# A graph network's node sums on one core: edges of the parts moved, limits judged in the tail, front reordered, one group of nodes finished on ScalarE

## What was changed

- The parts begin at steps 0, 98, 196, 278, 336, 374 instead of 0, 100, 204, 284, 340, 375; `FULL` and the lists of units follow. The last unit of part 3 goes from step 380 to 379, the first of part 4 from step 384 to 382; 11 units of part 4 stand in the last block of steps and 3 in the one before, where 14 stood in the last.
- The limits are no longer judged between the steps and the tail, but in two pieces as events of the tail, at k = 6 and k = 10, each ahead of the `add_sums` there.
- `make_bias` goes from before the first split to behind the first one-hot of step 0; ScalarE's `attention(0)` and `scale_rows(0)` go ahead of the tanh of step 1.
- Group 2 is shifted and scaled by ScalarE in 14 operations with a column of scales and one of biases (-mean/deviation, a small product on VectorE), behind the squares of group 3; GpSimd leaves out `L675` and `L659` for it, and waits with group 6's `y` until ScalarE has read group 2's.
- The guard is one operation, `(den <= 0) + den`.

```diff
-STARTS = (0, 100, 204, 284, 340, 375)
+STARTS = (0, 98, 196, 278, 336, 374)
-FULL = (384, 384, 288, 160, 96, 0)
+FULL = (352, 352, 288, 192, 96, 0)
-UNITS = {13: ((0, 3, 8, 16),), 14: ((0, 6, 0, 16),), 21: ((0, 4, 0, 11),), 26: ((1, 3, 8, 16),), 27: ((1, 6, 0, 16),), 34: ((1, 4, 0, 11),),
-         36: ((2, 4, 8, 16),), 37: ((2, 7, 0, 16),), 41: ((2, 7, 0, 16),), 42: ((2, 7, 0, 16),),
-         43: ((3, 6, 8, 16),), 44: ((3, 12, 0, 16),), 45: ((3, 12, 0, 16),), 46: ((3, 12, 0, 16),), 47: ((3, 7, 0, 9),),
-         48: ((4, 14, 0, 14),)}
+UNITS = {13: ((0, 4, 4, 16),), 14: ((0, 6, 0, 16),), 21: ((0, 3, 0, 8),), 25: ((1, 3, 8, 16),), 26: ((1, 6, 0, 16),), 33: ((1, 4, 0, 11),),
+         35: ((2, 2, 12, 16),), 36: ((2, 8, 0, 16),), 40: ((2, 7, 0, 16),), 41: ((2, 7, 0, 16),), 42: ((2, 1, 0, 2),),
+         43: ((3, 11, 0, 16),), 44: ((3, 11, 0, 16),), 45: ((3, 11, 0, 16),), 46: ((3, 11, 0, 16),), 47: ((3, 5, 0, 7), (4, 3, 12, 16)),
+         48: ((4, 11, 0, 14),)}
-LOOPS = {3: (9, None, 0, ((1, 10),)), 15: (6, 0, 6, ((2, 15),)), 28: (6, 1, 6, ((3, 14),)), 38: (3, 2, 8, ((4, 28), (5, 28)))}
+LOOPS = {3: (9, None, 0, ((1, 10),)), 15: (6, 0, 6, ((2, 15),)), 27: (6, 1, 6, ((3, 14),)), 37: (3, 2, 8, ((4, 28), (5, 28)))}
...
+                    if f in ON_SCALAR:
+                        continue
                     pool.wait_ge(mean_ready, f + len(FINISH) * again + 1)
...
+                if isinstance(s, int) and s == 1:
+                    act.wait_ge(low_ready, 1)
+                    attention(0, 0, 0)
+                    scale_rows(0, 0)
                 if last:
                     attention(s - 2, v, h)
...
+            def shift(f, again=0):
+                b, n, _ = FINISH[f]
+                q = place(f)
+                act.wait_ge(bias_made, before(f, again, ON_SCALAR) + 1)
...
+                for k in range(n):
+                    m = nc.scalar.activation(result(f)[:, k, :], y[q][:, k, :], ACT.Identity, scale=var[:, q, k, :], bias=bias[:, q, k, :])
+                m.then_inc(y_shifted, 1)
...
                 for f in range(len(FINISH)):
                     finish(f, again)
+                    if f - 1 in ON_SCALAR:
+                        shift(f - 1, again)
                     if f > 0:
                         send(f - 1, again)
...
-            make_bias()
...
                     first_onehot(0)
+                    make_bias()
                     dve.wait_ge(dst_in, 16)
...
-                events = {}
+                events = {6: [(find_limits, 0)], 10: [(judge_limits, 0)]}
...
-                nc.vector.tensor_scalar(fix[:, q, 0:n, :], acc[:, b:b + n, D:D + 1], 0.0, None, ALU.is_le).then_inc(fixed, 1)
-                dve.wait_ge(fixed, m + 1)
-                nc.vector.tensor_tensor(fix[:, q, 0:n, :], acc[:, b:b + n, D:D + 1], fix[:, q, 0:n, :], ALU.add).then_inc(den_added, 1)
+                nc.vector.scalar_tensor_tensor(out=fix[:, q, 0:n, :], in0=acc[:, b:b + n, D:D + 1], scalar=0.0, in1=acc[:, b:b + n, D:D + 1],
+                                               op0=ALU.is_le, op1=ALU.add).then_inc(den_added, 1)
...
+                if f in ON_SCALAR:
+                    dve.wait_ge(rstd_ready, m + 1)
+                    nc.vector.tensor_tensor(bias[:, q, 0:n, :], mean[:, q, 0:n, :], var[:, q, 0:n, :], ALU.mult).then_inc(bias_made, 1)
```

More of the change, by code:

```diff
@@ L91, in node_sums_kernel @@
     ON_VECTOR = (1, 3, 5, 6, 7, 8)
+    ON_SCALAR = (2,)
+    ON_POOL = (0, 4)
     BASES = 16
@@ L222, in node_sums_kernel @@
         mean = sb("mean", [P, YR + 2, 14, 1])
+        bias = sb("bias", [P, YR + 2, 14, 1])
         sq = sb("sq", [P, 14, D])
@@ L335, in node_sums_kernel @@
         z_scaled = sem("z_scaled")
+        y_shifted = sem("y_shifted")
+        bias_made = sem("bias_made")
         y_added = sem("y_added")
@@ L467, in outs_before, with before @@
             return sum(n for e, n in each if e < f) + again * sum(n for _, n in each)
-        def scaled_before(f, again, vector):
-            kind = [e for e in range(len(FINISH)) if (e in ON_VECTOR) == vector]
+        CENTRED = tuple(f for f in range(SHARED) if f not in ON_SCALAR)
+        def before(f, again, kind):
             return len([e for e in kind if e < f]) + again * len(kind)
@@ L657, in stretch @@
                     pool.wait_ge(rstd_ready, f + len(FINISH) * again + 1)
-                    pool.wait_ge(y_centred, f + SHARED * again + 1)
+                    pool.wait_ge(y_centred, before(f, again, CENTRED) + 1)
                     nc.gpsimd.tensor_tensor(result(f)[:, 0:n, :], result(f)[:, 0:n, :], var[:, place(f), 0:n, :].to_broadcast([P, n, D]), ALU.mult).then_inc(z_scaled, 1)
@@ L666, in finish_nodes_pool @@
                         pool.wait_ge(y_squared, f - YR + len(FINISH) * again + 1)
+                    if f - YR in ON_SCALAR or again:
+                        pool.wait_ge(y_shifted, len([e for e in ON_SCALAR if e <= f - YR]) + again * len(ON_SCALAR))
                     nc.gpsimd.tensor_tensor(y[q][:, 0:n, :], acc[:, b:b + n, 0:D], den[:, q, 0:n, :].to_broadcast([P, n, D]), ALU.mult).then_inc(y_scaled, 1)
@@ L669, in finish_nodes_pool @@
                     nc.gpsimd.tensor_tensor(y[q][:, 0:n, :], y[q][:, 0:n, :], xres[:, b:b + n, :], ALU.add).then_inc(y_added, 1)
-                    if f > 0 and f - 1 not in ON_VECTOR:
+                    if f - 1 in ON_POOL:
                         stretch(f - 1)
+                    if f in ON_SCALAR:
+                        continue
                     pool.wait_ge(mean_ready, f + len(FINISH) * again + 1)
@@ L969, in step @@
                     make_rel(0)
-                if isinstance(s, int) and s == 1:
-                    act.wait_ge(low_ready, 1)
-                    attention(0, 0, 0)
-                    scale_rows(0, 0)
                 if isinstance(s, int) and s == CLEAR_AT:
@@ L1010, in send @@
                 if f in ON_VECTOR:
-                    act.wait_ge(y_ready, scaled_before(f, again, True) + 1)
+                    act.wait_ge(y_ready, before(f, again, ON_VECTOR) + 1)
+                elif f in ON_POOL:
+                    act.wait_ge(z_scaled, before(f, again, ON_POOL) + 1)
                 else:
-                    act.wait_ge(z_scaled, scaled_before(f, again, False) + 1)
+                    act.wait_ge(y_shifted, before(f, again, ON_SCALAR) + 1)
                 if b + n < NB:
```

41 lines of the change are left out of this document (22 added, 19 removed).

## The program it belongs to

```python
hidden = tanh(edge_attr @ W1 + b1) @ W2 + b2
msg    = x[dst] * hidden                      # 200000 x 64
attn   = exp(msg @ coef)                      # 200000 x 1
num    = segment_sum(msg * attn, src, 12500)
den    = segment_sum(attn, src, 12500)
y      = x + where(den > 0, num / den, num)
out    = (y - mean(y)) / sqrt(var(y) + 1e-5)  # per node
```

## Where the time went without the edit

| | |
|---|---|
| median of 3 runs | 2110.33 us (2104.79 to 2113.41) |
| the profiled execution | 2104.5 us, of which the span from its first to its last instruction is 2102.6 us |
| mean granted TensorE clock | 0.867 of full speed |
| longest in the chain that ended last | POOL 45%, PE 23%, issue 17%, DMA 6% |

### One profiled run, no edit

One profiled execution on the slowest core, in us unless ns is written; L12 is line 12 of the kernel. 1 busy time (PEld: TensorE's weight loads), 2 busy tenths in 40 slices (PEclk: granted clock), 3 DMA queues, 4 the chain that ended last, 5 costly groups with the idle time before them and its releaser, 6 DMA issues.

```text
span 2102.6 us, 52057 instructions
## 1 busy us (share of the span) xinstructions
PE 1741.0 (83%) x15750; PEld 1455.1 (69%) x15750; DVE 1448.9 (69%) x3417; ACT 953.6 (45%) x3763; POOL 1559.7 (74%) x1601
## 2 busy tenths in 40 slices
PE   7867777767889997977779898897889998999794
PEld 5645555545678886855567787785778886888694
DVE  7855555555668776755567787776778786877777
ACT  5644444444444443544444443445444454444335
POOL 5777777777777777777777777777777777777745
PEclk9987777888898999988798998988899898999795
DMA  6633333446455556433344655643567754544452
GB/s 188 174 99 96 108 101 98 109 106 155 135 149 151 153 146 175 115 84 89 81 132 128 168 162 136 181 111 85 151 166 184 188 140 126 154 134 118 122 127 67
DMA packets 318060, 278.01 MB, mean 132 GB/s; under 512 B 134700, under 2 KB 260863, under 8 KB 317899
## 3 DMA queue, kind: packets, MB, share of 16 engines
q1 hardware_dynamic: 251203, 213.18, 39.7%
q0 software_dynamic: 50048, 52.95, 7.8%
q10 hardware_dynamic: 16648, 9.92, 1.8%
HBM read 186.66 MB, written 89.21 MB: 131 GB/s over the span
## 4 chain that ended last, share of the span: by engine, by line
POOL 45%; PE 23%; issue 17%; DMA 6%; DVE 4%; ACT 2%; SPq 2%; POOLq 0%; DVEq 0%; ACTq 0%
POOL scattered_rows L649 45%; PE bank L827 7%; DMA scattered_rows<-rows,slot 5%; PE bank L761 4%; PE bank L778 3%; PE bank L771 2%; PE bank L848 2%; PE bank L752 1%; PE bank L759 1%; ACT rows L932 1%; PE bank L724 1%; PE bank L744 1%; DMA win<-in_x 1%; PE bank L726 1%; ACT sq L1001 1%
## 5 line engine op out<-in xcount | busy, mean ns | idle before, releaser
L649 POOL DMA_INDIRECT scattered_rows<-rows,slot x1564 | 1516.7, 970 | 494.4 <-issue 465.0
L1200 DVE TENSOR_REDUCE slot<-bank 128x4 uint32<-128x396 f32 x391 | 221.0, 565 | 456.7 <-DMA scattered_rows<-rows,slot 414.0
L827 PEld LDWEIGHTS bank<-back_all,index_f 128*128 128x128 f32 x3444 | 438.4, 202 | 20.4 <-issue 9.7
L827 PE MATMUL bank<-back_all,index_f 128*128 128x65 f32 x3444 | 434.4, 282 | 6.4 <-DVE acc L1255 6.2
L932 ACT ACTIVATE rows<-rows 128x64 f32<-128x64 f32 x1564 | 411.6, 337 | 0.1
L941 ACT COPY xg<-bank 128x256 f32<-128x256 f32 x391 | 145.6, 372 | 545.1 <-PE bank L771 519.9
L724 PE MATMUL bank<-hot,drop_own 128*128 128x396 bf16 x391 | 144.7, 370 | 270.4 <-DVE slot L1200 269.2
L949 ACT COPY edT<-bank 128x256 f32<-128x256 f32 x391 | 143.3, 367 | 483.8 <-PE bank L752 482.3
L761 PE MATMUL bank<-W2d,h 128*128 128x128 f32 x1564 | 320.0, 334 | 0.0
L778 PE MATMUL bank<-edT,W1d 128*128 128x256 f32 x782 | 298.0, 466 | 2.6 <-ACT edT L949 2.6
L724 PEld LDWEIGHTS bank<-hot,drop_own 128*128 128x128 bf16 x391 | 46.4, 119 | 340.6 <-DVE slot L1200 335.5
(11 more groups left out here) (146 smaller groups left out, 2874.3 us busy)
## 6 DMA issues: line engine op xcount, KB each, us to landing
ed<-in_edge_attr SPq DMA_DIRECT2D x390, 128.0 KB
rel_all<-relative_dst SPq DMA_DIRECT2D x194, 256.0 KB
back_all<-scattered_rows SPq DMA_DIRECT2D x98, 330.0 KB
scattered_rows<-rows,slot POOLq DMA_INDIRECT x1564
back_all<-scattered_rows SPq DMA_DIRECT2D x49, 264.0 KB
win<-in_x SPq DMA_DIRECT2D x391, 32.0 KB
back_all<-scattered_rows SPq DMA_DIRECT2D x49, 198.0 KB
scattered_rows<-zero ACTq DMA_DIRECT2D x14, 462.0 KB
```

The costliest lines, as they stand in the source:

```text
L649: nc.gpsimd.indirect_dma_start(out=rows_dram[:, :], out_offset=bass.IndirectOffsetOnAxis(ap=slot[:, v, j:j + 1], axis=0), in_=rows[:, v, j ...
L827: m = pe.matmul(psSums[un.half][:, b * ACC:(b + 1) * ACC], pick0[un.c][:, un.pick, b * CAP[un.c] + k, :], back0[un.c][:, un.v, b, k, 0:ACC ...
L1200: nc.vector.tensor_reduce(slot[:, u, :], psRank[:, 0:J * NBK].rearrange("p (j b) -> p j b", j=J), AX.X, ALU.max).then_inc(slot_ready, 1)
```

## On the chip

New time over old: 0.9956, so close to no change.

The changed kernel takes 2097.24 us (median of 5 runs, 2097.01 to 2099.23) against 2109.39 us for the kernel before (5 runs, 2102.31 to 2113.41): a ratio of 0.9956, 95% interval 0.9937 to 0.9974, so 9.3 us less (5.5 to 13.3).

A forecast was written before the change was run, and what follows sets the result against it. GpSimd's scatters were taken to bound the steps, so only front and tail could move. Savings of 2.3 + 0 + 3.5 + 1.0 = 6.8 us gave 2097.7 profiled; with 5.8 us from profile to median, 2103.5, range 2095 to 2111.

The forecast's parts named there:

- The parts' edges: End of the steps: fewer units in the last steps, less a slightly longer stall; 2.3 us saved, bounds 8.6 saved, 2.2 lost.
- the stall at part 4's first read: SP's first read of part 4 waits for part 3's sums; VectorE stood 5.66 us, expected to grow by 0.6 us.
- The front: Ahead of the first scatter: reordering lets it start up to 1.26 us earlier but gains 0; bounds 0.54 saved, 0.5 lost.
- Rival (d): Front: the whole train of scatters starts 1.26 us earlier, 2102 us; chance 0.61 together with the forecast.
- The limits: Between last accumulate and tail: 4.7 us leave, 1.2 come back in the tail; 3.5 us saved, bounds 4.7 and 0.
- The possible extra of 1.45 us: Tail's start: TensorE's 28 products take 3.45 instead of 4.90 us if its clock holds; not counted, kept for the range.
- Guard and group 2: Finishing of the groups: one-operation guards and ScalarE's shifts together save 1.0 us; bounds 2.2 saved, 0.5 lost.
- a wait of 0.84: VectorE's mean behind the next group's squares waited 0.84 us for GpSimd; said to absorb most of ScalarE's 1.4 us delay.
- the contention that the prediction feared: Finishing: the two-input fused guard may wait on memory interfaces shared with GpSimd, making one guard's 0.3 us gain zero.
- Rival (a): Steps end 5 us earlier, limits hide, TensorE keeps its clock, guards pass: 12 us saved, 2098 us; chance 0.24.
- Rival (b): Gain handed back: stall grows 4 us, limits hold up TensorE, ScalarE delays squares 1.4 us; near 2110 us; chance 0.10.
- (c): Slower: SP stands still at part 4's first read until VectorE runs dry for windows; 2121 us; chance 0.05.

## Looking back

### Why the prediction was right or wrong

The sum made against the profiled execution, 2097.7 us, met the profiled execution after, 2097.19, but by terms that cancel, which is luck: against the prediction the edges gave 2.8 us more, the end took 1.95 that the prediction did not have, and the limits and the finishing gave 0.4 less. The forecast of the median, 2103.5, came out 6.3 us too high, inside the range, and within 0.5% as was held likeliest. Of the 6.3 us 5.8 are the step from the profiled execution to the median, which was carried over from the kernel before; after the change the median, 2097.24, stands at the profiled run. By the ratio the gain is 9.3 us where 6.8 were said.

**The parts' edges: the term was mis-sized**, 2.3 us in the prediction, 5.1 in the trace, 4.8 by itself. The prediction priced the stall at part 4's first read as a wait of VectorE, and that wait did grow as little as said (0.33 us measured, 0.6 said). The step that failed is what follows the wait: the stall idles TensorE, its clock then falls, and a slow TensorE, not VectorE, paces the steps behind it, for 17.1 us before and 10.2 after, with a fall of the lead of 7.8 and 3.5 us. The prediction looked at the clock in the tail alone. Nor did it count that an earlier stall leaves more steps to make up for it (4.9 us of the growth), or that two units of part 3 leave the last fifteen steps. The three units of part 4 that it did count, put back, moved the last accumulate by 2.85 us in one profile but not the ratio, so their price stays open.

**The front** gave 0 as said, for the reason said: the idle ahead of step 1 grew from 0.84 to 2.13 us. Rival (d) falls.

**The limits** gave 4.62 - 1.39 = 3.2 us in the trace and 3.6 by themselves, 3.5 said. The place where they come back, behind the seventh pick and ahead of the eighth, is as forecast, and so is the size: with the same 5.2 us of slow clock the stretch is 1.2 us shorter without them. The hole in TensorE is smaller than that, 0.49 us; VectorE has no slack until 2012.64. The possible extra of 1.45 us did not come: 28 products took 5.14 us. The granted clock had fallen to 0.50 at 1983.7 already, ahead of the first pick, and came back at 1990.5; the 5 us from 1980 to 1985 held 3.73 us of TensorE's work.

**Guard and group 2** gave 0.85 us up to VectorE's last operation, 1.0 said, but as a sum of two terms that were both off: the guards gave 2.0 (2.2 was the bound), and ScalarE's shifts cost 1.16, which were to be mostly absorbed by a wait of 0.84. Their length was right, 4.73 us for 14 against 4.66. The rule of the Trainium skill (ScalarE: Activation LUTs, Rules for kernel authors) that additions and multiplications go to VectorE spoke against this part. The trace agrees on the work itself: VectorE scales a group in 1.53 us at 2064.32, ScalarE's fourteen operations took 4.73. The stage's busy shares, by which the prediction decided, did not see the cost. No run here put group 2 on VectorE, however; the kernel that did better had it on GpSimd. The guard at 2068.22 took 0.64 us instead of 0.18 to 0.24 and ended with GpSimd's centring of the group before, which started at 2067.13 and took 1.69; so the contention that the prediction feared was there, and small.

**The end was not in the prediction at all**: 1.95 us behind ScalarE's last branch. What the prediction called one bound of the part, 0.5 us lost, is passed by it: with it, the part loses 1.1 us in the trace. The Trainium skill (Runtime: NRT & Kernel Launch, Instruction fetch mechanics) says that a taken branch to code outside the fetched window waits for a fetch; the trace agrees, with one packet more on q14, inside the gap, and 2.49 us for 0.44.

Of the signs: no guard over 1 us, shifts in 4 to 5 us, step 1's scatter at 26.09 and the pick within 0.32 us of the last accumulate were seen. The steps' end came 6.8 us earlier against the last scatter, not 1 to 5. And the tail from first pick to end got longer, 110.08 against 107.58 us, which the prediction gave as a sign of being wrong: it is 1.39 between first pick and first guard, most of it the limits, and 1.95 from the branch, against 0.85 saved. Rival (a) had the 5 us at the steps' end and nearly the time (2098); of its other steps the guards passed, but the limits did not hide and TensorE did not keep its clock. Rival (b) had the delay by ScalarE's operations nearly right (1.4 us, 1.16 measured) and nothing else; (c) did not come.

### What to carry to other kernels

Where one engine bounds a long loop and another ends it, look at the last steps by themselves, with the granted clock beside the waits: a wait of one engine can cost less than the slow TensorE behind it. Work moved to an idle engine is priced by what stands behind it on that engine, not by its busy share, and code added to a path that does not run can still cost at the branch that skips it. Before a stage is shortened further, follow the chain: here VectorE waited 1.39 us for the last scatter and its read as soon as the steps ended at 1984.33.

### What the runs showed that was not expected

A branch over unused code, from its end to the next instruction: 0.44 or 0.45 us in nine kernels without the shifts on ScalarE, 2.42 to 2.71 us in four with them, 0.13 us where most of that code was left out. In the four a packet of q14 starts inside the gap, in the ten others none does.

A small operation of VectorE beside GpSimd: the one-input scaling of the mean, 14 columns, took 0.82 us at 2042.64 and at 2075.44, and 0.17 elsewhere; both times it ended with a scaling of GpSimd (2041.74 to 2043.43 and 2074.54 to 2076.23).

The time wanders less with the new edges: 2.1 to 5.9 us between the lowest and the highest of 5 to 12 runs, against 8.5 to 14.5 us of 10 to 35 runs with the old. Among sets of 12 runs it is 5.9 us with the new edges alone and 8.5 to 11.4 with the old. Whether the slow stretch is the reason was not tested.
